# Feed-forward layer of batches 0 and 1 placed in the last iterations of the first attention

**Profile.** How to read it: one execution, slowest core, us unless ns; L and a number is a source line. 1 busy time by engine, 2 the same in 40 slices (tenths; PEclk the granted TensorE clock), 3 DMA queues, 4 the chain that set the end, 5 groups by cost and what they waited for, 6 DMA issues and landing times. The chain is left out here.

```text
span 1379.4 us, 25073 instructions
## 1 busy us (share of the span) xinstructions
PE 1223.8 (89%) x7096; PEld 773.8 (56%) x7096; DVE 824.5 (60%) x2197; ACT 636.7 (46%) x1769; POOL 625.3 (45%) x717
## 2 busy tenths in 40 slices
PE   2689999983589999999999999998999999999998
PEld 1233343331256656666666666666677777777775
DVE  6878888853356766667666676665443333433445
ACT  1156776772345545454555554544333333333332
POOL 4334444421333354545544455543316656656561
PEclk9999999995699999999999999999999999999999
DMA  8444444414997021120200000001936666666667
GB/s 304 95 103 114 115 110 104 112 26 149 352 351 219 5 63 37 36 61 29 69 23 21 29 29 29 21 29 41 342 95 110 104 105 109 104 106 108 104 98 199
DMA packets 140842, 146.91 MB, mean 107 GB/s; under 512 B 13544, under 2 KB 132936, under 8 KB 140456
## 3 DMA queue, kind: packets, MB, share of 16 engines
q1 hardware_dynamic: 116648, 114.74, 29.2%
q0 software_dynamic: 24064, 30.57, 13.1%
HBM read 68.70 MB, written 76.16 MB: 105 GB/s over the span
## 5 line engine op out<-in xcount | busy, mean ns | idle before, releaser
L1859 POOL DMA_INDIRECT token_sums<-h_results,h_rows x128 | 197.4, 1542 | 158.8 <-DVE h_results L1838 84.0
L528 ACT ACTIVATE probs<-ps_prob 128x512 f32<-128x512 f32 x256 | 147.3, 597 | 76.8 <-PE ps_prob L294 74.0
L447 DVE TENSOR_REDUCE top<-ps_score 128x2 f32<-128x512 f32 x256 | 168.2, 678 | 16.0 <-PE ps_score L294 13.7
L1687 PE MATMUL h_ps_gu<-w_gu,h_x_t 128*128 x512 | 173.1, 460 | 0.1
L1700 ACT ACTIVATE h_act_gate<-h_ps_gu 128x176 f32<-128x176 f32 x160 | 50.7, 317 | 253.1 <-PE h_ps_gu L1687 253.1
L1821 DVE TENSOR_TENSOR h_h<-h_ps_gu,h_act_gate 128x176 f32<-128x176 f32 x160 | 54.5, 341 | 150.9 <-ACT h_act_gate L1700 144.6
L1677 PE MATMUL h_ps_y<-w_down,h_h_t 88*128 x512 | 134.5, 385 | 0.0
L988 PE MATMUL g_ps_proj<-w_q,g_x_t 128*128 128x512 f32 x256 | 122.4, 601 | 9.6 <-ACT g_values L1379 9.6
L1050 PE MATMUL g_ps_x<-w_o,g_out_t 128*128 128x256 f32 x512 | 121.3, 380 | 0.9 <-ACT g_out_t L1399 0.9
L294 PE MATMUL ps_score<-k_stack,q_stack 48*128 48x256 bf16 x512 | 94.6, 290 | 27.3 <-DVE top L447 12.6
L771 POOL DMA_INDIRECT expert_rows<-r_xn,r_send_row x96 | 99.6, 1038 | 37.6 <-issue 24.4
(11 more groups left out here) (232 smaller groups left out, 2526.3 us busy)
## 6 DMA issues: line engine op xcount, KB each, us to landing
expert_rows<-empty SPq DMA_DIRECT2D x3, 6800.0 KB, 44.4
h_rows<-expert_rows SPq DMA_DIRECT2D x128, 136.0 KB, 2.5
stack_scratch<-parts SPq DMA_DIRECT2D x192, 64.0 KB, 2.0
w_gu<-in_d_gu SPq DMA_DIRECT2D x32, 352.0 KB
q_stack<-stack_scratch SPq DMA_DIRECT2D x32, 192.0 KB, 3.3
k_stack<-stack_scratch SPq DMA_DIRECT2D x32, 192.0 KB, 4.3
expert_rows<-empty SPq DMA_DIRECT2D x1, 5848.0 KB, 24.7
w_down<-in_d_down SPq DMA_DIRECT2D x8, 704.0 KB
```

The costliest lines, as they stand in the source:

```text
L447: dve.tensor_reduce(top[:, b % 2, half, j, 2 * couple:2 * couple + 2], ps_score[j][:, :].rearrange("p (k n) -> p k n", k=2), AX, ALU.max). ...
L528: act.activation(probs[:, couple % 2, half, j], ps_prob[j][:, :].rearrange("p (k n) -> p k n", k=2), ACT.Exp, scale=float(HD0) ** -0.5).th ...
L1687: mm = pe.matmul(ps_gu[s % 2][:, 0:2 * FE].unsqueeze(1), x_t[:, (turns(s) - 1) % 2, k, :], up_weights(s, k), start=(k == 0), stop=(k == KE ...
L1859: pool.indirect_dma_start(keep.sums[n % 2][:, :], bass.IndirectOffsetOnAxis(ap=rows[:, n % ROWS_AHEAD, :].bitcast(U32)[:, ROW_TOKEN:ROW_TO ...
```

**Starting point.**

- median of 3 runs: 1386.44 us (1385.8 to 1387.44)
- profiled execution: 1381.25 us, its span 1379.4 us
- TensorE busy: 1223.8 us (89%)
- VectorE, ScalarE, GpSimd busy: 824.5, 636.7, 625.3 us
- mean granted TensorE clock: 0.975

**Computes.**

```python
def _qlinear(x, w):
    wq, ws = _quant_weight(w)        # -1, 0, 1 and one scale
    xq, xs = _quant_act(x)           # rounded to 127 steps of each row's largest value
    y = jnp.einsum('bsi,oi->bso', xq, wq)
    return y * xs * ws
gate = jax.nn.silu(_qlinear(x, w_gate))     # 256 -> 1024
up = _qlinear(x, w_up)
return _qlinear(gate * up, w_down)          # 1024 -> 256
...
x = x + tanh(g_xattn[0]) * attention0(layernorm(x), ctx)
x = x + tanh(g_ffn[0]) * ffn0(layernorm(x))
x = x + tanh(g_xattn[1]) * attention1(layernorm(x), ctx)     # 16 heads of 128
x = x + tanh(g_ffn[1]) * experts(layernorm(x))               # 32 experts, 6 of them for each token
```

**Modification.** The functions of layer 0's feed-forward move, with their bodies as they were, into `feed_forward_tools`, used by both blocks; they now take the PSUM bank as an argument. Each queue of the first attention gets a function `ahead`, called at the end of each unit (GpSimd: of each iteration), which carries the whole layer for batches 0 and 1 and the quantising of batch 2. It uses the attention's banks: `ps_qk`, which has no projections any more, and `ps_score`, free after the last score. For batch 1 VectorE does the rounding of the hidden values. The middle loop starts at i = -1 and has a normalisation of batch 0 ahead of it. The inverse deviations are computed in parts (batches 0 to 2, 3 to 14, 15), and the first of the six zero fills is issued at the end of the first attention.

```diff
+AHEAD = 2
 # TensorE, first attention
+            def ahead(i, v):
+                if i == LAST - 3 and v == 12:
+                    pe.wait_ge(k_read, NB)
+                    ffn.turn_quantised(pe, 0, ps_qk)
+                elif i == LAST - 2 and v in (4, 8, 12):
+                    if v == 4:
+                        pe.wait_ge(top_rows_ready, LAST - 1)
+                    ffn.gate_up(pe, 0, v // 4 - 1, ps_qk)
+                elif i == LAST - 1 and v == 4:
+                    pe.wait_ge(top_rows_ready, LAST)
+                    ffn.gate_up(pe, 0, 3, ps_qk)
+                elif i == LAST - 1 and v == 9:
+                    pe.wait_ge(f_w.hidden_ready, 2 * PIECES)
+                    ffn.turn_quantised(pe, 1, ps_qk)
+                elif i == LAST and v == 0:
+                    pe.wait_ge(score_read, UNITS * NB)
+                    ffn.turn_hidden(pe, 0, ps_score[1])
+                elif i == LAST and v in (1, 5, 9, 13):
+                    ffn.gate_up(pe, 1, v // 4, ps_score[0])
+                    if v == 1:
+                        ffn.come_down(pe, 0, ps_score[1])
+                elif i == LAST + 1 and v == 9:
+                    pe.wait_ge(f_w.done, 1)
+                    ffn.turn_hidden(pe, 1, ps_score[1])
+                elif i == LAST + 1 and v == 11:
+                    ffn.come_down(pe, 1, ps_score[1])
 # VectorE
+            def ahead(i, v):
+                if i == LAST - 3 and v in (0, 1, 2, 3):
+                    if v == 0:
+                        dve.wait_ge(keep.rstd_done, 6)
+                    ffn.quantise(dve, 0, v)
+                elif i == LAST - 2 and v in (0, 1, 2, 3):
+                    ffn.quantise(dve, 1, v)
+                elif i == LAST - 2 and v in (6, 10, 14):
+                    piece(0, v // 4 - 1, ps_qk)
+                elif i == LAST - 1 and v == 6:
+                    piece(0, 3, ps_qk)
+                elif i == LAST - 1 and v in (7, 8, 9, 10):
+                    ffn.hidden_scale(dve, 0, v - 7)
+                elif i == LAST and v in (2, 6, 10, 14):
+                    piece(1, v // 4, ps_score[0])
+                elif i == LAST and v in (3, 4, 5):
+                    ffn.finish_down(dve, 0, v - 3, ps_score[1])
+                elif i == LAST + 1 and v in (0, 1, 2, 3):
+                    ffn.hidden_scale(dve, 1, v)
+                elif i == LAST + 1 and v == 4:
...
+                elif i == LAST + 1 and v in (5, 6):
+                    ffn.whole_hidden(dve, 1, v - 5)
+                elif i == LAST + 1 and v in (7, 8, 9, 10):
+                    ffn.quantise(dve, 2, v - 7)
+                elif i == LAST + 1 and v in (12, 13, 14):
+                    ffn.finish_down(dve, 1, v - 12, ps_score[1])
 # ScalarE has the like: round_x, quantised_out, curve_of, round_hidden, hidden_out
 # GpSimd, at the end of iteration i
+            def ahead(i):
+                if i == LAST - 4:
+                    pool.wait_ge(stats_step, 2 * NB + 2 * (AHEAD + 1))
+                    inverse_deviation(pool, keep, 2, slice(0, AHEAD + 1))
...
+                elif i in (LAST - 3, LAST - 2):
+                    ffn.gates(pool, i - LAST + 3)
+                    ffn.whole_x(pool, i - LAST + 3)
+                elif i == LAST - 1:
+                    ffn.scale_out(pool, 0)
+                    for half in range(2):
+                        ffn.whole_hidden(pool, 0, half)
+                elif i == LAST:
+                    pool.wait_ge(stats_step, 2 * NB + 2 * LAST)
+                    inverse_deviation(pool, keep, 3, slice(AHEAD + 1, LAST))
+                    ffn.deviation(pool, 0)
+                elif i == LAST + 1:
+                    ffn.scale_out(pool, 1)
+                    ffn.gates(pool, 2)
+                    ffn.whole_x(pool, 2)
+                    ffn.deviation(pool, 1)
...
             pool.wait_ge(stats_step, 4 * NB)
-            inverse_deviation(pool, keep, 2)
+            inverse_deviation(pool, keep, 4, slice(LAST, NB))
 # middle block
         def run(step):
-            for i in range(-4, NB):
+            for i in range(AHEAD - 3, NB):
                 step(i)
...
+            normalise(0)
...
-                if down is not None:
-                    normalise(down)
+                if 0 <= i + 2 < NB:
+                    normalise(i + 2)
```

More of the change, by code:

```diff
@@ L164, in layer0_attention @@
         w_rounded, w_cut = sem("w_rounded"), sem("w_cut")
-        f_w = keep.ffn
+        zeros_made = sem("zeros_made")
+        f_w, ffn = keep.ffn, feed_forward_tools(keep)
+        LAST = NB - 1
         block = ctx.enter_context(nc.Block())
@@ L243, in _ @@
                 sp.dma_start(dst, src).then_inc(keep.attention_in, 16)
+            sp.dma_start(keep.tokens[:, :], w.tokens).then_inc(keep.tokens_in, 16)
             run(step)
+            sp.wait_ge(top_in[LAST % SLOTS], 32 * (LAST // SLOTS + 1))
+            sp.wait_ge(zeros_made, 2)
+            fill(sp, keep, 0)
             sp.wait_ge(keep.attention_in, 4 * 16)
@@ L355, in step @@
                     if third is not None and v == 2:
+                        if third == LAST - 2:
+                            pe.wait_ge(f_w.x_read, 1)
+                        elif third == LAST - 1:
+                            pe.wait_ge(f_w.hidden_ready, 2 * (PIECES - 1))
+                        elif third == LAST:
+                            pe.wait_ge(f_w.x_read, 2)
                         turn_top(third)
@@ L370, in step @@
                         merge(fourth)
+                    ahead(i, v)
                 if i == -3:
@@ L473, in finish, with piece @@
                                          ALU.mult, ALU.add).then_inc(x_done, 1)
+            def piece(b, k, bank):
+                ffn.multiply(dve, b, k, bank)
+                ffn.hide(dve, b, k, bank)
+            def ahead(i, v):
[18 more added lines that the diff above has]
+                elif i == LAST + 1 and v == 4:
+                    dve.wait_ge(f_w.h_mult_ready, 2)
+                    dve.tensor_scalar(f_w.hidden[:, :], f_w.hidden[:, :], f_w.h_mult[:, 1, :], MAGIC, ALU.mult, ALU.add).then_inc(f_w.h_rounded, 1)
+                elif i == LAST + 1 and v in (5, 6):
[4 more added lines that the diff above has]
+                    ffn.finish_down(dve, 1, v - 12, ps_score[1])
             def step(i):
@@ L540, in rows_out, with ahead @@
                 act.activation(top_rows[:, :], ps_qk[0:3 * HEADS0, :].bitcast(BF16)[:, 0:N0], ACT.Copy).then_inc(top_rows_ready, 1)
+            def ahead(i, v):
+                if i == LAST - 3 and v == 5:
+                    ffn.round_x(act, 0)
+                elif i == LAST - 3 and v == 13:
+                    ffn.quantised_out(act, 0, ps_qk)
+                elif i == LAST - 2 and v in (5, 9, 13):
+                    ffn.curve_of(act, 0, v // 4 - 1, ps_qk)
+                elif i == LAST - 2 and v == 6:
+                    ffn.round_x(act, 1)
+                elif i == LAST - 1 and v == 5:
+                    ffn.curve_of(act, 0, 3, ps_qk)
+                elif i == LAST - 1 and v == 10:
+                    ffn.quantised_out(act, 1, ps_qk)
+                elif i == LAST - 1 and v == 12:
+                    ffn.round_hidden(act, 0)
+                elif i == LAST and v == 0:
+                    ffn.hidden_out(act, 0, ps_score[1])
+                elif i == LAST and v in (1, 5, 9, 13):
+                    ffn.curve_of(act, 1, v // 4, ps_score[0])
+                elif i == LAST + 1 and v == 9:
+                    ffn.hidden_out(act, 1, ps_score[1])
+                elif i == LAST + 1 and v == 12:
+                    ffn.round_x(act, 2)
             def step(i):
@@ L649, with fill @@
 RMS_EPS = 1e-6
+def fill(sp, keep, k):
+    if k < FILLS - 2:
+        count = min(FILL, ALL_ROWS // P - k * FILL)
+        rows = keep.rows[k * FILL * P:(k * FILL + count) * P, :].rearrange("(n p) d -> p n d", p=P)
+        sp.dma_start(rows, keep.empty[:, :].unsqueeze(1).broadcast_to([P, count, ROW])).then_inc(keep.filled, 16)
+    else:
+        rows = keep.sums[k - FILLS + 2][:, :].rearrange("(n p) d -> p n d", p=P)
+        sp.dma_start(rows, keep.empty[:, 0:D].unsqueeze(1).broadcast_to([P, SUM_ROWS // P, D])).then_inc(keep.filled, 16)
@@ new lines, in feed_forward_tools, with turn_quantised, gate_up, turn_hidden @@
+def feed_forward_tools(keep):
+    f = keep.ffn
+    w_gu = [f.ternary[:, k, :].rearrange("p (k f) -> p k f", k=KD) for k in range(2)]
+    w_d = f.ternary[:, 2, :].rearrange("p (k n) -> p k n", k=KF)
+    class Pieces:
+        pass
+    on = Pieces()
+    def turn_quantised(pe, b, bank):
+        pe.wait_ge(f.int_ready, b + 1)
+        for c in range(KD):
+            mm = pe.transpose(bank[:, :].bitcast(BF16)[:, c * P:(c + 1) * P], f.x_int[:, c * P:(c + 1) * P], keep.identity_bf[:, :])
+        mm.then_inc(f.x_turned, 1)
+    def gate_up(pe, b, k, bank):
+        pe.wait_ge(f.x_read, b + 1)
+        if k:
+            pe.wait_ge(f.hidden_ready, 2 * (PIECES * b + k))
+        for o in range(2):
```

(180 more changed lines are left out.)

140 lines of the change are left out of this document (40 added, 100 removed).

**Effect.** New time over old: 0.9764, so faster.

The kernel takes 1353.36 us (median of four runs, 1348.11 to 1354.65) against 1386.12 us for the kernel before, a ratio of 0.9764 with a 95% interval of 0.9732 to 0.9795: 32.8 us less. The profiled execution took 1348.11 us, its span is 1346.2 us, so it is 33.2 us shorter than the one profiled before.

What follows compares the result with a forecast made beforehand. The prediction held that nothing is full where the change acts: TensorE follows the feed-forward layer hand to hand with other engines. 35 + 3 - 14 - 2 gave 22 to 24 us less: 1363 us, between 1354 and 1372.

Steps and rivals of the forecast that it cites:

- a stretch of 36 us: Middle block's first vector instruction to batch 0's transpose: moving the feed-forward layer ahead removes some 35 us.
- What the moved work costs: Attention's last five iterations: eight 2.64 us pieces are 21 us, about a third hidden, so 14 us stay.
- The way to a slower kernel that the prediction named: Feed-forward waits hold up the attention's queues; its tail grows by the whole 36 us and more: 1391 us; slower 0.03.
- the first remaining step of the middle loop: Middle loop's first step left: it loses the second half of batch 1's layer, another 3 us less.
- The clock term: First projections of the middle block: they run partly at the lower clock level, 2 us more than before.

**Why the time fell, and by more than was predicted.**

The prediction was 1363 us, 1354 to 1372; the measured 1353.36 us lies just under that range. The direction and the mechanism were right, and its sizes were off.

**The main cause: a stretch of 36 us in which one chain of links between engines had the chip to itself is gone from the path.** Before, batch 0's rows were transposed for the second attention 36.35 us after the middle block's first vector instruction (327.45 to 363.80), because the whole feed-forward layer of batch 0 and most of batch 1's came first, each engine waiting for the next. After, it is 0.84 us (333.45 to 334.29). The prediction took off 35 us for this, and the trace gives 35.5. It is the latency of the chain and not mainly TensorE's clock: with extra matmuls on TensorE in that stretch of the kernel before, most gate/up pieces took 0.60 us and not 1.01, and the stretch was still 33.4 us long. Its mean clock was then 0.84 and not 0.50. By the kernel before, in which TensorE was busy 11.78 us of the stretch, the full clock could save 5.9 us at most (an estimate).

**What the moved work costs: 14 us were predicted, about 11 measured.** With the layer of both batches left out the kernel took 1342.34 us, 11.0 less than with it. In the two profiles the attention's last five iterations grew by 12.6 us (65.64 to 78.27), part of which is the clock, 0.93 in the mean against 0.98. So the total came near by luck, for its reasoning was wrong: 2 to 3 us were expected in each of the five iterations, and iterations 12, 13 and 14 grew by 3.2, 2.7 and 6.2 us, iterations 15 and 16 by 0.6 together. Batch 1 costs nothing that shows: with batch 0's layer alone left out the time was 1342.65 us, with batch 1's alone left out 1353.49. The way to a slower kernel that the prediction named, growth by the whole 36 us, did not come. Batch 1's gate, up and down lie in iterations 15 and 16, where no maxima are left for VectorE; before, it was busy there 1.27 and 1.50 us of 10. Batch 0 lies mostly in iterations 12 to 14, where TensorE was busy 9.26 us of the 10 from 290 to 300, and where every wait in an in-order queue also holds up scores and exponents. Two such waits are seen in TensorE's timeline after:

```profile
265.25 0.27 PE L812 MATMUL ps_qk<-identity_bf,f_x_int 128*128 128x128 bf16 x2 [1.85 <-POOL f_x_int L925]
...
294.69 0.39 PE L302 MATMUL ps_score<-k_stack,q_stack 48*128 48x256 bf16 x1 [1.11 <-DVE top L492]
```

In the first, the attention's scores stood behind the transpose of batch 0's quantised rows, which GpSimd had not finished. In the second, they waited for a maximum that had queued behind the layer's own reduction over 1024 hidden values, as VectorE's rows show:

```profile
292.82 1.21 DVE L868 TENSOR_REDUCE f_h_top<-f_hidden 128x1 f32<-128x1024 f32 x1
293.95 0.68 DVE L492 TENSOR_REDUCE top<-ps_score 128x2 f32<-128x512 f32 x1
```

How the rest of batch 0's price divides among single waits was not tried. Nor was it tried whether batch 1 is cheap for its place alone, or also because its hidden values are rounded and turned into whole numbers on VectorE, where batch 0's use ScalarE and GpSimd.

Behind each of these two waits the granted clock fell from 1.00 (264 to 266, and 292 to 294 us) to 0.50 (268 to 270, and 296 to 300):

```profile
292.00:294.00 2.00, 1.38 (x18) 0.39 (x14) 2.00 (x4) 1.75 (x4) 0.00 (x0) 1.00 0.00 0
...
296.00:298.00 2.00, 2.00 (x20) 0.40 (x20) 1.43 (x5) 0.83 (x2) 0.00 (x0) 0.50 0.00 0
```

From TensorE's busy times with and without each layer, an estimate, some 3 of the 12.6 us are clock. These runs don't show that the waits brought it: the kernel before with extra matmuls, whose attention has no feed-forward work in it, was at 0.50 from 278 to 286 and from 312 to 318 us.

The Trainium skill, "Trainium Architecture — The Big Picture", section "What this means for kernel authors", says that the engines run in parallel and one does not block another unless a semaphore stands between them. The trace agrees for batch 1 (8.4 us more on VectorE, 0.55 us on the stretch), and batch 0's two waits show the other half of the sentence.

**The step of the prediction that failed: the first remaining step of the middle loop, and its clock above all.** The prediction took off 3 us for the lost half of batch 1's layer, and added 2 for a clock that would be lower than before: 1 us net. Measured: 30.75 us before, 26.53 after, 4.2 us less. The clock term had no ground. The prediction thought that the feed-forward work ahead of the first projections had readied TensorE's clock, and the trace before shows 0.50 all through that work. Both kernels begin the step at 0.50 (before from 364 to 368 us, after from 334 to 338), so the start alone gives no ground for 2 us more. The rows are before and then after:

```profile
366.00:368.00 2.00, 2.00 (x4) 0.97 (x3) 0.09 (x1) 1.48 (x3) 0.65 (x1) 0.50 1.12 352
```

```profile
336.00:338.00 2.00, 2.00 (x3) 0.67 (x2) 0.00 (x0) 0.00 (x0) 0.00 (x0) 0.50 1.01 310
```

Over the whole step the mean clock was 0.83 before and 0.89 after, higher and not lower. With the extra matmuls in the gap, and all of batch 1's work left in, the same step took 27.12 us at 0.96. So the clock and the lost work both count, and these runs don't divide the 4.2 us between them.

The Trainium skill, "Advanced Engine Details and Errata", section "Clock Domains", says that the array's clock is gated to 1.2 GHz when idle. The trace before agrees: 0.50 was granted, of 2.4 GHz, from 320 to 330 us, in which there was no matmul. It shows more than that, 0.50 still from 340 to 350, in which TensorE was busy for 2.42 us:

```profile
320.00:330.00 10.00, 0.00 (x0) 0.00 (x0) 2.38 (x10) 0.51 (x1) 3.83 (x5) 0.50 0.08 19
...
340.00:350.00 10.00, 2.42 (x14) 1.33 (x14) 3.77 (x10) 2.07 (x4) 3.42 (x4) 0.50 1.13 352
```

**A term that was not in the sum: the border between the blocks.** From the last addition of the attention to the first vector instruction of the middle block it took 7.56 us before (319.89 to 327.45) and 5.15 after (328.30 to 333.45). On GpSimd's timeline before, the power for the inverse deviations of all 16 batches stood at the end of the attention; after, only the last batch's does:

```profile
321.48 2.94 POOL L76 TENSOR_TENSOR rstd<-rstd,minus_half 128x16 f32<-128x16 f32 x1
```

```profile
329.86 0.56 POOL L76 TENSOR_TENSOR rstd<-rstd,minus_half 128x1 f32<-128x1 f32 x1
```

That is 2.38 of the 2.41 us. The diff shows this split, and the prediction gave it no price.

The sum, from the two profiles:

| term | predicted, us | measured, us |
|---|---|---|
| stretch ahead of batch 0's transpose | -35 | -35.5 |
| border between the blocks | 0 | -2.4 |
| first remaining step | -3 and +2 | -4.2 |
| last five iterations of the attention | +14 | +12.6 |
| up to iteration 12, which is as before | 0 | -4.2 |
| the next step | 0 | +0.5 |
| sum | -22 | -33.2 |

The fifth row is no effect of the change that these runs show: in the profiles of the three runs with one or both batches left out, whose code up to there is that of the kernel after, iteration 12 begins at 255.02 to 256.20 us, against 254.73 in the kernel before and 250.51 in the one after. Without it the profiles give 29.0 us less, and 30.6 with the 11.0 us that leaving out both layers gave back in place of the 12.6. The medians give 32.8; the 2 to 4 us between can't be placed, since only one execution of each kernel has a trace. The change also issues the first zero fill earlier, and no run tries that alone; from the third remaining step on, the steps are equally long in both traces (37.77 and 37.78 us for the third).

**What to carry to other kernels.**

A stretch where each engine waits for the next in one chain can leave the path at nearly its whole length (35.5 of 36.35 us here), if the chain's data are ready earlier and another stage can run beside it. What the work costs in its new place is a sum of its own. Look for a place where the queues of that other stage have run empty: one layer cost 11 us where they were full, and a second with the same matmuls, one to two iterations later, nothing that shows. Before counting on a clock, read the rows of the stretch ahead: TensorE had work there and still got 0.50. And price what stands at a border between blocks on every engine, small operations too; the power over 16 columns was 2.94 us of it.

**What the runs showed of the hardware that was not expected.**

The granted clock varies between executions of the same instructions, and in the attention this is worth several microseconds. In the kernel before with the extra matmuls in the middle block, the last five iterations of the attention hold the very instructions of the kernel before, and took 72.82 us at a mean clock of 0.86, against 65.64 at 0.98:

```profile
255.16:327.98 72.82, 62.96 (x590) 22.77 (x590) 40.91 (x80) 46.36 (x93) 19.07 (x37) 0.86 0.17 43
```

Busy times of VectorE, ScalarE and GpSimd are the same within 0.4 us; TensorE's is 6.3 us longer. A difference of that size between two single profiles, in a stretch where TensorE binds, says nothing about a change until the clocks beside it are compared.
